# An eight-core fused encoder: expert shares of two images spread by DMA, column tiles for the router and some products, and a new written-out order and bank table

## The chip, the cores and the metric

The kernel runs on all 8 cores of one Trainium2 chip. Each core handles 4 of the 32 images and the cores exchange nothing. The metric is device time in microseconds of the slowest core, as the median of several runs. A profile is one execution, read on its slowest core; it numbers time from that core's first instruction.

## The reference, cut to what matters

```
h = patches(x) @ W.T + b                  # 28*28 patches of 8*8 -> 784 tokens of 64 features
h = concatenate([h, txt])                 # 816 tokens of 64 features per image
n = layernorm(h)
Q, K, V = n @ Wq + bq, n @ Wk + bk, n @ Wv + bv
h = h + softmax(Q @ K.T / 8) @ V          # one head, 816 x 816 scores per image
n = layernorm(h)
rh = relu(n @ router_w1 + router_b1)      # 32 hidden features
p = softmax(rh @ router_w2 + router_b2)   # 6 experts
top_w, top_i = top_k(p, 2); r = softmax(top_w)
e = relu(relu(n @ w1 + b1) @ w2 + b2) @ w3 + b3      # all six experts, 64 -> 64 -> 64 -> 64
h = h + sum over the two chosen experts of r * e
```

## The kernel before

The 816 tokens of an image lie in two layouts. Token rows: 102 partitions times 8 groups of 64 features (`h1`, `xc`, `xn`); this is where layer norms, the division of the attention rows and the routing run. Turned: features on the partitions, and two halves of 408 tokens side by side on partitions 0 to 63 and 64 to 127 (`x1`, `x2`, `shifted`, `act1`, `scaled`).

Per image `b`, in the names of the code, with the line that the profile shows for each:

- `embed` (TensorE, L884), sums and a layer norm on VectorE, ScalarE and GpSimd, `norm1_turned` (L894), `query` (L907).
- `scores(b, t)` for 7 tiles of 128 keys or queries (L920) gives only the row maximum: `row_maximum` (VectorE, L1668). GpSimd makes a diagonal of it, `shift(b, h)` (L930) spreads it, and ScalarE copies it to `shifted` (L1380).
- `scores_t(b, n)` for 6 units (L940) forms the shifted scores; `exps` (ScalarE, L1388) takes their exponential; `attend(b, t)` for 6 tiles (L954) accumulates in the bank `blend`. The last 48 tokens of two images are handled together in `last_scores` (L967) and `attend_last` (L980). `attn(b)` (L993) applies the value weights, `attn_rows` (VectorE, L1677 and L1682) divides.
- `norm2_turned` (L1003), `router` (L1012), `routed_high` (ScalarE, L1423) and `routed_low` (VectorE, L1691), which split the router's hidden features in a rounded part and a remainder, `logits` (L1022), `read_logits` (L1706, L1710) and 20 steps `route(b, k)` on VectorE. They end in the weights `wts` of 6 experts, rounded and remainder in `wts_parts`.
- `weights_turned(b)` (L1030) transposes these; `masked_shares(b)` (VectorE, L1806) copies them into `shares_t`, masked by tile; `spread_shares(b, q)` for the three expert pairs `q` (L1041) multiplies by a 0/1 matrix `pick_w`, so that each token's share stands on all 64 feature partitions of its expert; `spread_copy(b, q)` (ScalarE, L1438) copies that into `spread`.
- `hidden1` (L1054), `relu1` (ScalarE, L1461), `hidden2` (L1066), `scale_pair(b, q)` (VectorE, L1827), which takes the second ReLU and multiplies by `spread`, and `expert_out` (L1089), each for three pairs; `expert_bias` (L1077); then `moe_copy` and `moe` add the two halves, `back` (L1101) returns to token rows, `add_moe` adds, and SyncE stores.

The four images are software-pipelined. The order of every engine is written out by hand as a list of such calls, and the table `BANK_USES` gives each use of PSUM its bank; a use waits for the readers of what stood in its banks before. Nothing is reordered by a scheduler, so an instruction that waits holds up all that stands behind it on its engine.

TensorE's products have four shapes on the array: 128 rows by 128 columns, 64 by 128 (`scores`, `scores_t`, `query`), 128 by 64 (`attend`) and 64 by 64 (`hidden1`, `hidden2`, `expert_out`, `last_scores`). Products on disjoint parts of the array run beside each other. The calls `wake(0, n)` are products of zeros in bfloat16 whose result nobody reads.

Of `scores_t` the weights are a slice of `x1` of 64 partitions and 128 tokens:

```
mm = pe.matmul(bank(u, k)[:, 0:HALF], x1[rows, b % RING, t * P:(t + 1) * P],
               side(shifted[rows, b % 2, :], h), start=True, stop=True)
```

Of the kernel before, what the change touches and what calls it, by code (L numbers as in the profile page):

```python
# [58 lines left out]

UNITS = tuple(((2 * k, h), (2 * k + 1, h)) for h in range(2) for k in range(NT // 2))  # L60
# [38 lines left out]
def width(t):  # L99
# [7 lines left out]
    (0, ("wake", 0), 7, 1),  # L107
    (0, ("wake", 1), 0, 1),
    (0, ("wake", 2), 7, 1),
    (0, ("wake", 3), 0, 1),  # L110
    (0, ("wake", 4), 7, 1),
    (0, ("wake", 5), 0, 1),
    (0, ("wake", 6), 4, 1),
    (0, ("embed", 0), 6, 1),
    (0, ("embed", 1), 2, 1),
    (0, ("wake", 7), 5, 1),
    (0, ("turned",), 7, 1),
    (0, ("wake", 9), 1, 1),
    (1, ("embed", 0), 4, 1),
    (0, ("expert_w",), 5, 1),  # L120
    (0, ("wake", 10), 1, 1),
    (0, ("wake", 11), 3, 1),
    (0, ("norm1", 0), 7, 1),
    (0, ("wake", 12), 3, 1),
    (0, ("score_w",), 1, 1),
    (0, ("norm1", 1), 0, 1),
    (0, ("wake", 13), 3, 1),
    (2, ("embed", 0), 6, 1),
    (0, ("wake", 14), 3, 1),
    (0, ("query",), 0, 2),  # L130
    (0, ("first_w",), 4, 1),
    (0, ("wake", 15), 3, 1),
    (0, ("scores", 0), 6, 2),
    (0, ("scores", 1), 2, 2),
    (3, ("embed", 0), 5, 1),
    (0, ("scores", 2), 6, 2),
    (1, ("norm1", 0), 4, 1),
    (0, ("scores", 3), 2, 2),
    (0, ("wake", 8), 5, 1),
    (0, ("scores", 4), 6, 2),  # L140
    (0, ("scores", 5), 2, 2),
    (1, ("query",), 4, 2),
    (0, ("scores", 6), 6, 2),
    (0, ("shift", 0), 0, 1),
    (0, ("scores_t", 0), 2, 2),
    (0, ("scores_t", 1), 6, 2),
    (0, ("shift", 1), 1, 1),
    (1, ("scores", 0), 2, 2),
    (0, ("scores_t", 2), 6, 2),
    (1, ("scores", 1), 2, 2),  # L150
    (0, ("scores_t", 3), 0, 2),
    (0, ("scores_t", 4), 6, 2),
    (1, ("scores", 2), 2, 2),
    (0, ("blend",), 0, 1),
    (1, ("scores", 3), 1, 2),
    (0, ("scores_t", 5), 6, 2),
    (1, ("scores", 4), 2, 2),
    (1, ("scores", 5), 6, 2),
    (1, ("shift", 0), 4, 1),
    (1, ("scores", 6), 2, 2),  # L160
    (1, ("scores_t", 0), 6, 2),
    (1, ("scores_t", 1), 2, 2),
    (1, ("shift", 1), 5, 1),
    (2, ("norm1", 0), 1, 1),
    (0, ("last_scores",), 5, 2),
    (1, ("scores_t", 2), 3, 2),
    (1, ("scores_t", 3), 1, 2),
    (1, ("blend",), 5, 1),
    (2, ("query",), 6, 2),
# [139 lines left out]
def encoder_kernel(nc, patches_in, text_in, embed_in, early_in, query_in, first_in, late_in, out):  # L309
    ctx = ExitStack()  # L310
    with ctx:
# [313 lines left out]
        def _(pool):  # L625
# [90 lines left out]
            def round1(b):  # L716
                round_x1(pool, b)
# [1347 lines left out]
```

## Time and profile before

| | us |
|---|---|
| median of 3 runs | 135.45 (135.12 to 136.65) |
| the profiled execution, its time | 134.27 |
| its span on the slowest core (core 0) | 132.5 |
| spans of the other cores | 131.4 to 132.2 |
| TensorE busy | 118.7 (90%) |
| VectorE busy | 90.4 (68%) |
| ScalarE busy | 74.0 (56%) |
| GpSimd busy | 51.9 (39%) |

The span runs from the first to the last instruction of the slowest core, and the execution's time is 1.8 us longer. The busy time of TensorE counts a product until its last result is out, while the next is already streaming; so the distance between the starts of two groups, and not their durations, tells what a group occupies of the engine.

### The profile page before, as it was taken

What the parts mean: (1) busy time and instruction counts of PE and PEld (TensorE: products, weight loads), DVE (VectorE), ACT (ScalarE), POOL (GpSimd) and SP (SyncE); (2) the same over time, 40 slices, a digit from 0 to 9 for tenths busy, and PEclk for the clock granted to TensorE, in tenths of its full rate; (3) what the DMA queues carried; (4) which work ended last, traced back from release to release, by engine and by line L of the source; (5) the groups of instructions that cost most, each with busy time, mean ns of one, the idle gap of its engine ahead of it and who ended that gap; (6) DMA issues with size and microseconds to landing.
All of it is one profiled execution on the core that took longest, in us unless ns stands there. A gap on an engine that the chain in (4) does not pass through costs nothing.

```text
span 132.5 us, 2404 instructions; the slowest of 8 cores (131.4 to 132.5 us)
## 1 busy us (share of the span) xinstructions
PE 118.7 (90%) x801; PEld 57.6 (44%) x802; DVE 90.4 (68%) x212; ACT 74.0 (56%) x127; POOL 51.9 (39%) x83
## 2 busy tenths in 40 slices
PE   6797887999999989998999999999989999999920
PEld 2355453344342544654344354356454654544310
DVE  0198699476800598767989149768999898968440
ACT  3144974874299292478433954578848755635100
POOL 5027588988858629950643006250040000000000
PEclk9999999999999999999999999999999999999996
DMA  3981323000022320000000000000000110010012
GB/s 117 170 263 26 80 62 85 8 0 0 5 63 63 71 63 0 0 0 0 5 0 0 0 0 5 0 0 0 0 5 0 23 42 5 0 46 17 5 36 90
DMA packets 8971, 4.48 MB, mean 34 GB/s; under 512 B 7164, under 2 KB 8457, under 8 KB 8956
## 3 DMA queue, kind: packets, MB, share of 16 engines
q1 hardware_dynamic: 8664, 4.11, 12.8%
q10 hardware_dynamic: 296, 0.23, 0.8%
q8 instruction: 7, 0.11, 0.4%
q14 instruction: 4, 0.03, 0.1%
HBM read 2.66 MB, written 1.67 MB: 33 GB/s over the span
## 4 chain that ended last, share of the span: by engine, by line
PE 45%; DVE 6%; issue 1%; ACT 1%; DVEq 0%; ACTq 0%
PE work L954 7%; PE work L1054 7%; PE work L1066 7%; PE work L1089 6%; PE work L940 5%; PE work L1041 3%; DVE first_rows L1827 3%; PE work L1012 2%; PE work L993 2%; PE work L920 1%; PE work L1003 1%; DVE h L1845 1%; DVE minus_max L1668 1%; PE work L1022 1%; PE work L980 1%
## 5 line engine op out<-in xcount | busy, mean ns | idle before, releaser
L1668 DVE TENSOR_REDUCE minus_max<-work 128x1 f32<-128x816 f32 (+1 forms) x28 | 27.2, 1001 | 7.0 <-PE work L920 6.8
L1388 ACT ACTIVATE probs<-work 128x816 f32<-128x816 f32 x24 | 19.7, 848 | 13.4 <-PE work L940 13.3
L643 POOL TENSOR_TENSOR rstd<-var,minus_half 102x8 f32<-102x8 f32 (+1 forms) x9 | 13.6, 1513 | 21.9 <-DVE var L1640 21.8
L940 PE MATMUL work<-shifted,x 64*128 64x408 f32 x96 | 20.8, 531 | 1.0 <-ACT shifted L1380 0.6
L954 PE MATMUL work<-probs,keys 128*64 128x408 f32 x96 | 19.3, 519 | 0.1
L1827 DVE SCALAR_TENSOR_TENSOR first_rows<-work,minus_b,spread 128x408 f32<-128x408 f32 x24 | 14.1, 637 | 3.1 <-PE work L1066 2.1
L920 PE MATMUL work<-x_hi,query_hi 64*128 64x408 f32 x56 | 12.1, 448 | 1.9 <-DVE minus_max L1668 1.1
L633 POOL TENSOR_TENSOR max_diag<-early,minus_max 128x256 fp32r<-128x256 f32 (+1 forms) x16 | 8.3, 524 | 12.0 <-DVE minus_max L1668 7.2
L1438 ACT ACTIVATE spread<-work 128x816 f32<-128x816 f32 x12 | 10.0, 848 | 4.0 <-PE work L1041 4.0
L940 PEld LDWEIGHTS work<-shifted,x 64*128 64x128 f32 x96 | 8.3, 185 | 8.7 <-issue 5.9
L1461 ACT ACTIVATE act<-work 128x816 f32<-128x816 f32 x12 | 10.0, 850 | 3.5 <-PE work L1054 3.3
L1066 PE MATMUL work<-act,late 64*64 64x408 f32 x96 | 10.6, 516 | 0.6 <-DVE first_rows L1827 0.6
L920 PEld LDWEIGHTS work<-x_hi,query_hi 64*128 64x128 f32 x56 | 5.5, 183 | 11.8 <-issue 10.8
L1054 PE MATMUL work<-x,expert_w 64*64 64x408 f32 x96 | 10.3, 509 | 0.0
L1089 PE MATMUL work<-first_rows,late 64*64 64x408 f32 x48 | 9.8, 509 | 0.0
L1089 PE MATMUL work<-first_rows,other 64*64 64x408 f32 x48 | 9.7, 509 | 0.0
L954 PEld LDWEIGHTS work<-probs,keys 128*64 128x64 f32 x96 | 5.9, 136 | 7.9 <-issue 7.5
L1364 ACT ACTIVATE x<-work 64x408 f32<-64x408 f32 (+1 forms) x16 | 7.4, 462 | 0.6 <-PE work L894 0.3
L563 POOL TENSOR_TENSOR h<-xc,h 102x512 f32<-102x512 f32 x3 | 3.8, 1266 | 9.5 <-DVE xc L1682 9.5
L1041 PE MATMUL work<-shares_t,pick_w 112*128 112x408 f32 x24 | 7.4, 401 | 0.0
L837 PE MATMUL work<-idle_w 128*128 128x512 bf16 x15 | 6.0, 497 | 1.2 <-DVE idle_w L1848 1.2
L1677 DVE RECIPROCAL inv_sum<-work 102x8 f32<-102x8 f32 x4 | 0.8, 208 | 9.1 <-PE work L993 9.1
(139 smaller groups left out, 194.1 us busy)
## 6 DMA issues: line engine op xcount, KB each, us to landing
key_rows<-first_rows SPq DMA_DIRECT2D x8, 102.0 KB
keys<-key_rows SPq DMA_DIRECT2D x4, 192.0 KB, 2.4
out<-h SPq DMA_DIRECT2D x3, 204.0 KB
late<-in_late SPq DMA_DIRECT2D x1, 409.5 KB, 6.9
patches<-in_patches SPq DMA_DIRECT2D x1, 392.0 KB, 6.1
out<-h SPq DMA_DIRECT2D x2, 102.0 KB
patches<-in_patches SPq DMA_DIRECT2D x2, 98.0 KB, 3.3
patches<-in_patches SPq DMA_DIRECT2D x1, 196.0 KB, 5.2
```

The lines of the kernel that those rows point to most:

```text
L643: pool.tensor_tensor(into, values, tokens_of(minus_half[:, :], b, k, p), ALU.pow).then_inc(rstd_ready[k][b], 1)
L920: mm = pe.matmul(bank(u, h)[:, 0:HALF], query_hi[rows, b % 2, t * P:(t + 1) * P], side(x1_hi[rows, b % 2, :], h), start=True, stop=True)
L940: mm = pe.matmul(bank(u, k)[:, 0:HALF], x1[rows, b % RING, t * P:(t + 1) * P], side(shifted[rows, b % 2, :], h), start=True, stop=True)
L954: mm = pe.matmul(part(u)[rows], keys[:, b % RING, t, :], side(probs[:, b % 2, t, :], h), start=(t == 0 and b % 2 == 0), stop=(t == WHOLE_T ...
L1041: mm = pe.matmul(bank(u, j)[:, 0:HALF], pick_w[0:PAIRED, q, j].rearrange("p c f -> p (c f)"), shares_t[0:PAIRED, b % 2].rearrange("p t r - ...
L1054: mm = pe.matmul(bank(u, h)[HALVES[j], 0:HALF], expert_w[rows, e * D:(e + 1) * D], x2[rows, b % RING, :], start=True, stop=True)
L1066: mm = pe.matmul(bank(u, j)[HALVES[c], 0:HALF], w2[rows, q, HALVES[j]], act1[rows, b % 2, q, c ^ j, :], start=True, stop=True)
L1089: mm = pe.matmul(bank(u, c)[HALVES[c ^ j], 0:HALF], out_w[rows, q, :], scaled[rows, 2 * q + j, :], start=(c == 1 and q == 0), stop=(q == P ...
L1388: act.activation(probs[:, b % 2, t:t2 + 1, h * HALF:(h + 1) * HALF], pair(u), ACT.Exp, scale=SCALE).then_inc(read[u.bank], 1)
L1438: act.activation(spread[:, b % 2, q, :, :], pair(u), ACT.Copy).then_inc(read[u.bank], 1)
L1668: dve.tensor_reduce(minus_max[0:n, b, t:t + 1], pair(u)[0:n], AX.XY, ALU.max, negate=True).then_inc(read[u.bank], 1)
L1827: last = dve.scalar_tensor_tensor(out=scaled[:, e, :], in0=bank(u, j)[:, 0:HALF], scalar=minus_b2[:, q, j:j + 1], in1=spread[:, b % 2, q, ...
```

## The change

Five things change.

1. For the images in `SENT = (0, 1)` the expert shares no longer go through `spread_shares` and `spread_copy`. `weights_turned` makes a second transposition of `wts`, `shares_copy` on VectorE copies it into SBUF, SyncE writes it to the DRAM tensor `share_rows` and reads it back in 6 DMAs per image, each with a source that is repeated over 64 partitions, straight into `spread`. `scale_pair` waits for those DMAs. Images 2 and 3 keep the products.
2. The router's first product becomes two column tiles of 64 over 204 tokens each, without the split in rounded part and remainder; `logits` is 2 products instead of 4 (or 4 tiled ones); `routed_low` and one of the two additions of `read_logits` are gone, and `prepare_router2` moves from GpSimd to ScalarE.
3. Some `scores_t`, `attn` and `logits` calls take their weights in two column tiles of at most 64 (`TILED`).
4. Of 16 `wake` products 6 are left, and none stands ahead of the first `embed`.
5. The orders of all engines and the bank table are new.

```diff
-            (0, ("wake", 0), 7, 1),
+            (0, ("embed", 0), 5, 1),
...
+SENT = (0, 1)
+def column_tiles(m, tiled):
+    return (slice(0, D), slice(D, m)) if tiled else (slice(0, m),)
...
+            def send_shares(b):
+                sp.wait_ge(shares_copied, SENT.index(b) + 1)
+                sp.dma_start(share_rows[SENT.index(b)].rearrange("e (g r) -> (e g) r", g=G), share_copy[:, :]
+                             ).then_inc(shares_stored, 16)
+            def load_shares(b):
+                sp.wait_ge(shares_stored, 16 * (SENT.index(b) + 1))
...
+                by_pair = share_rows[SENT.index(b)].rearrange("(q j) (h n) -> q (j h) n", j=2, h=2)
+                for q in range(PAIRS):
+                    for rows, blocks in ((HALVES[0], slice(0, 4, 3)), (HALVES[1], slice(1, 3))):
+                        sp.dma_start(spread[rows, b % 2, q, :, :],
+                                     by_pair[q, blocks, :].unsqueeze(0).broadcast_to([D, 2, HALF])
+                                     ).then_inc(spread_loaded[b][q], 16)
...
                 turn_keys(3)
+            send_shares(0)
+            load_shares(0)
+            send_shares(1)
+            load_shares(1)
                 store(0, 0)
...
-            def scores_t(b, n):
+            def scores_t(b, n, tiled=False):
-                    mm = pe.matmul(bank(u, k)[:, 0:HALF], x1[rows, b % RING, t * P:(t + 1) * P],
-                                   side(shifted[rows, b % 2, :], h), start=True, stop=True)
+                    for m in column_tiles(P, tiled):
+                        mm = pe.matmul(bank(u, k)[m, 0:HALF], x1[rows, b % RING, t * P:(t + 1) * P][:, m],
+                                       side(shifted[rows, b % 2, :], h), start=True, stop=True)
...
-                pe.matmul(bank(u)[:, 0:HALF], router_w[:, :], x2[:, b % RING, :], start=True, stop=True
-                          ).then_inc(filled, 1)
+                tokens = x2[:, b % RING, :].rearrange("p (r c n) -> p r c n", c=2, n=ROWS)
+                for c, m in enumerate(HALVES):
+                    mm = pe.matmul(bank(u)[m, 0:2 * ROWS].rearrange("p (r n) -> p r n", r=2), router_w[:, :],
+                                   tokens[:, :, c, :], start=True, stop=True)
...
-                for t in range(TT):
-                    mm = pe.matmul(bank(u)[0:ROWS, t * n:(t + 1) * n], routed[:, t * ROWS:(t + 1) * ROWS],
-                                   router2[:, :, :].rearrange("p k e -> p (k e)"), start=True, stop=True)
+                for r in range(2):
+                    for m in column_tiles(ROWS, tiled):
+                        mm = pe.matmul(bank(u)[m, r * n:(r + 1) * n], routed[:, r * ROWS:(r + 1) * ROWS][:, m],
+                                       router2[:, :, :].rearrange("p k e -> p (k e)"), start=True, stop=True)
...
+                if b in SENT:
+                    mm = pe.transpose(bank(u)[0:SHARES, ROWS:2 * ROWS], wts[:, :, :, :].rearrange("p e h t -> p (e h t)"),
+                                      ident[0:ROWS, 0:ROWS])
...
+            def shares_copy(b):
+                if SENT.index(b):
+                    dve.wait_ge(shares_stored, 16 * SENT.index(b))
+                wait_filled(dve, use(b, "weights"))
+                dve.tensor_copy(share_copy[:, :], bank(use(b, "weights"))[0:SHARES, ROWS:2 * ROWS]
+                                ).then_inc(shares_copied, 1)
...
-                wait_read(dve, use(b, "spread", q))
+                if b in SENT:
+                    dve.wait_ge(spread_loaded[b][q], 32)
+                else:
+                    wait_read(dve, use(b, "spread", q))
```

Three places of the new order matter below. The first is TensorE at image 0's first `shift` (`max_diag,all_ones`). The products with `x,score_w` are `query(1)`, those with `x_hi,query_hi` are `scores`, those with `shifted,x` are `scores_t`. Before:

```order
L920 MATMUL work<-x_hi,query_hi 128x408 x4
L907 MATMUL work<-x,score_w 128x408 x2
L920 MATMUL work<-x_hi,query_hi 128x408 x2
L930 MATMUL work<-max_diag,all_ones 128x408
L940 MATMUL work<-shifted,x 128x408 x4
```

and in the changed kernel:

```order
L934 MATMUL work<-x_hi,query_hi 128x408 x4
L944 MATMUL work<-max_diag,all_ones 128x408
L921 MATMUL work<-x,score_w 128x408 x2
L955 MATMUL work<-shifted,x 128x408 x4
L944 MATMUL work<-max_diag,all_ones 128x408
```

`query(1)` has moved from ahead of image 0's last `scores` tile to behind the first `shift`.

The second is TensorE at the end of the attention of image 3, up to the products behind `attn(3)` (the second `value_w,blend_t` row). `probs,keys` is `attend(3, ...)`, `shares_t,pick_w` is `spread_shares`, `act,late` is `hidden2`, `x,expert_w` is `hidden1`, `early,wts_parts` and `early,wts` are `weights_turned`. Before:

```order
L940 MATMUL work<-shifted,x 128x408 x6
L954 MATMUL work<-probs,keys 64x408 x12
L1041 MATMUL work<-shares_t,pick_w 128x408 x2
L1066 MATMUL work<-act,late 64x408 x4
L1054 MATMUL work<-x,expert_w 64x408 x8
L1003 MATMUL work<-early,xn 128x102 x4
L993 MATMUL work<-value_w,blend_t 102x130 x4
L1041 MATMUL work<-shares_t,pick_w 128x408 x2
L1012 MATMUL work<-x,router_w 128x408
```

and in the changed kernel:

```order
L969 MATMUL work<-probs,keys 64x408 x4
L1091 MATMUL work<-act,late 64x408 x4
L955 MATMUL work<-shifted,x 64x408 x4
L841 MATMUL work<-late 48x64 x6
L969 MATMUL work<-probs,keys 64x408 x8
L1091 MATMUL work<-act,late 64x408 x4
L1079 MATMUL work<-x,expert_w 64x408 x4
L1010 MATMUL work<-value_w,blend_t 102x130 x4
L1020 MATMUL work<-early,xn 128x102 x4
L1051 MATMUL work<-early,wts_parts 112x102
L1055 MATMUL work<-early,wts 48x102
L1031 MATMUL work<-x,router_w 64x204 x2
```

The products with `shares_t,pick_w` are gone here, two `hidden2` pairs of image 0 now stand ahead of `attn(3)`, and the turning of image 1's weights follows `norm2_turned(2)`.

The third is VectorE behind image 0's weights (`wts_parts` is made there; `xc<-work,inv_sum` is `attn_rows(2)`, `first_rows<-work,minus_b,spread` is `scale_pair`). In the changed kernel the copy of the shares stands here, ahead of most of image 1's routing:

```order
L1722 TENSOR_REDUCE best<-lg 102x8
L1725 TENSOR_TENSOR below<-lg,best 102x8x6
L1728 SCALAR_TENSOR_TENSOR first_key<-below,late 102x48
L1803 COPY share_copy<-work 48x102
L1732 TENSOR_REDUCE top_key<-first_key 102x8
```

where before the masked copy alone stood:

```order
L1706 TENSOR_TENSOR lg_hi<-work,late 102x48
L1710 TENSOR_TENSOR lg<-lg_hi,work 102x48
L1721 TENSOR_REDUCE best<-lg 102x8
L1806 TENSOR_TENSOR shares_t<-work,row_of_tile 112x408
L1724 TENSOR_TENSOR below<-lg,best 102x8x6
```

The first `scale_pair`, which waits for the loaded shares, stands 17 rows behind the copy in the changed kernel.

## Rows read from the trace of the kernel before

**Rows 1.** The page: busy time and share of the span; then tenths and rates in 40 slices.
```profile
PE 118.7 (90%) x801; PEld 57.6 (44%) x802; DVE 90.4 (68%) x212; ACT 74.0 (56%) x127; POOL 51.9 (39%) x83
PEclk9999999999999999999999999999999999999996
GB/s 117 170 263 26 80 62 85 8 0 0 5 63 63 71 63 0 0 0 0 5 0 0 0 0 5 0 0 0 0 5 0 23 42 5 0 46 17 5 36 90
```

**Rows 2.** Chain that ended last: start, us, what; its shares first.
```profile
PE 45%; DVE 6%; issue 1%; ACT 1%; DVEq 0%; ACTq 0%
...
105.81 0.69 PE work L1054 x8
...
122.82 2.27 PE work L1089 x24
...
127.06 0.33 DVEq L311
```

**Rows 3.** In order of time (start, us): GpSimd's second diagonal, then TensorE.
```profile
20.11 0.61 POOL L633 TENSOR_TENSOR max_diag<-early,minus_max 128x256 fp32r<-128x256 f32 x1 [0.65 <-DVE minus_max L1668]
...
20.56 0.96 PE L907 MATMUL work<-x,score_w 64*128 64x408 f32 x4
21.03 0.67 PE L920 MATMUL work<-x_hi,query_hi 64*128 64x408 f32 x2
21.63 0.46 PE L930 MATMUL work<-max_diag,all_ones 128*128 128x408 f32 x1
22.73 1.64 PE L940 MATMUL work<-shifted,x 64*128 64x408 f32 x8 [0.65 <-ACT shifted L1380]
```

**Rows 4.** TensorE in order of time, where shapes alternate.
```profile
33.06 0.91 PE L954 MATMUL work<-probs,keys 128*64 128x408 f32 x4
33.89 0.45 PE L920 MATMUL work<-x_hi,query_hi 64*128 64x408 f32 x2
34.27 0.91 PE L954 MATMUL work<-probs,keys 128*64 128x408 f32 x4
35.11 1.64 PE L940 MATMUL work<-shifted,x 64*128 64x408 f32 x8
```

**Rows 5.** Groups by line and shape: count, busy us, mean ns, idle before.
```profile
L1041 PE MATMUL work<-shares_t,pick_w 112*128 112x408 f32 x24 | 7.4, 401 | 0.0
L1012 PE MATMUL work<-x,router_w 128*128 128x408 f32 x8 | 3.5, 514 | 0.0
L1438 ACT ACTIVATE spread<-work 128x816 f32<-128x816 f32 x12 | 10.0, 848 | 4.0 <-PE work L1041 4.0
L1691 DVE SCALAR_TENSOR_TENSOR routed<-work,routed 64x408 fp32r<-64x408 f32 x4 | 2.3, 585 | 1.1 <-ACT routed L1423 1.1
```

**Rows 6.** VectorE in order of time behind `attn(3)`, and a last `scale_pair`.
```profile
90.12 0.21 DVE L1677 RECIPROCAL inv_sum<-work 102x8 f32<-102x8 f32 x1 [0.42 <-PE work L993]
...
109.15 0.21 DVE L1724 TENSOR_TENSOR below<-lg,best 102x48 f32<-102x48 f32 x1
109.39 0.21 DVE L1727 SCALAR_TENSOR_TENSOR first_key<-below,late 102x48 f32<-102x48 f32 x1
...
122.88 1.19 DVE L1827 SCALAR_TENSOR_TENSOR first_rows<-work,minus_b,spread 128x408 f32<-128x408 f32 x2 [0.63 <-PE work L1066]
```

**Rows 7.** Busy us of each engine in the stretch behind `attn(3)`, and granted clock.
```profile
90.10:124.10 34.00, 33.38 (x305) 16.81 (x304) 29.98 (x85) 20.45 (x31) 1.64 (x1) 1.00 0.05 13
```

**Rows 8.** DMAs: size, and us from issue to landing.
```profile
patches<-in_patches SPq DMA_DIRECT2D x1, 392.0 KB, 6.1
raw_b<-in_late SPq DMA_DIRECT2D x2, 12.0 KB, 2.9
```

**Rows 9.** The opening, in order of time.
```profile
1.18 3.15 PE L837 MATMUL work<-idle_w 128*128 128x512 bf16 x7 [1.18 <-DVE idle_w L1848]
4.14 0.63 PE L884 MATMUL work<-embed_w,patches 128*98 128x128 f32 x4
...
6.41 0.42 DVE L1607 TENSOR_REDUCE total<-h 102x4 f32<-102x256 f32 x1 [1.08 <-DMA h<-in_text]
```

More of the change, by code:

```diff
@@ L143 @@
+    (0, ("expert_w",), 4, 1),
+    (0, ("scores", 0), 2, 2),
+    (0, ("scores", 1), 5, 2),
+    (3, ("embed", 0), 4, 1),
+    (0, ("scores", 2), 2, 2),
+    (1, ("norm1", 0), 7, 1),
+    (0, ("scores", 3), 4, 2),
+    (0, ("scores", 4), 2, 2),
+    (0, ("wake", 5), 6, 1),
+    (0, ("scores", 5), 4, 2),
     (0, ("scores", 6), 6, 2),
     (0, ("shift", 0), 0, 1),
-    (0, ("scores_t", 0), 2, 2),
+    (1, ("query",), 2, 2),
+    (0, ("scores_t", 0), 4, 2),
     (0, ("scores_t", 1), 6, 2),
     (0, ("shift", 1), 1, 1),
-    (1, ("scores", 0), 2, 2),
+    (1, ("scores", 0), 4, 2),
@@ new lines @@
+    (1, ("scores_t", 1), 5, 2),
+    (1, ("scores_t", 2), 0, 2),
+    (0, ("last_scores",), 3, 2),
+    (2, ("norm1", 0), 2, 1),
+    (1, ("blend",), 3, 1),
+    (1, ("scores_t", 3), 4, 2),
+    (0, ("attn",), 6, 2),
+    (1, ("scores_t", 4), 1, 2),
+    (2, ("query",), 4, 2),
+    (2, ("scores", 0), 1, 2),
+    (2, ("scores", 1), 6, 2),
+    (1, ("scores_t", 5), 0, 2),
+    (2, ("scores", 2), 6, 2),
+    (3, ("norm1", 0), 2, 1),
+    (2, ("scores", 3), 0, 2),
+    (2, ("scores", 4), 6, 2),
+    (0, ("norm2",), 0, 1),
@@ new lines @@
+    (0, ("hidden1", 2), 5, 2),
+    (3, ("attn",), 2, 2),
+    (2, ("norm2",), 4, 1),
+    (1, ("weights",), 0, 1),
+    (2, ("router",), 2, 1),
+    (1, ("hidden1", 0), 3, 2),
+    (0, ("moe",), 6, 2),
+    (2, ("logits",), 2, 1),
+    (1, ("hidden1", 1), 4, 2),
+    (0, ("hidden2", 2), 0, 2),
+    (1, ("hidden1", 2), 2, 2),
+    (2, ("hidden1", 0), 0, 2),
+    (1, ("hidden2", 0), 4, 2),
+    (2, ("hidden1", 1), 2, 2),
+    (2, ("hidden1", 2), 0, 2),
+    (3, ("norm2",), 6, 1),
+    (2, ("weights",), 7, 1),
@@ L1183, in _ @@
+            norm1_turned(3, 0)
             scores(2, 3)
-            attend(1, 3)
             scores(2, 4)
-            scores(2, 5)
             attend(1, 4)
             attend(1, 5)
+            norm2_turned(0)
+            shift(2, 0)
+            scores(2, 5)
+            router(0)
+            attn(1, TILED)
+            logits(0, TILED)
+            scores_t(2, 0, TILED)
             scores(2, 6)
-            norm2_turned(0)
-            attn(1)
-            shift(2, 0)
-            router(0)
+            query(3)
@@ L1233, in _ @@
+            scores_t(3, 3, TILED)
+            attend_last(1)
+            scores_t(3, 4, TILED)
+            attn(2, TILED)
             attend(3, 0)
             attend(3, 1)
+            hidden2(0, 0)
+            scores_t(3, 5, TILED)
+            prepare_bias(0)
             attend(3, 2)
@@ L1934, in _ @@
+            masked_shares(0)
+            route(1, 9)
+            attn_rows(2)
+            routes(1, range(10, 15))
+            total2(2)
+            subtract2(2)
+            scale_pair(0, 0)
+            route(1, 15)
+            variance2(2)
+            routes(1, range(16, 21))
+            prepare_bias(0)
+            scale_pair(0, 1)
             attn_rows(3)
+            shares_copy(1)
             residual(3)
+            total2(3)
             masked_shares(1)
-            routed_low(2)
```

678 lines of the change are left out of this document (288 added, 390 removed).

## The prediction

> **What bounds the kernel now.** I read the page first. TensorE is busy 90% of the span and no other engine over 68% [rows 1]. The chain of waits that ended last is TensorE's own products for 45% of the span and VectorE for 6%, with almost nothing that waits for nothing [rows 2]. So from the first row shift on (21.63 us, [rows 3]) to the last `expert_out` (122.82 + 2.27 = 125.09, [rows 2]) the time is what TensorE's queue takes, plus the places where it waits. The order of time shows what a group occupies: start to start. Eight records of a 64 by 64 product (four products of 408 columns, in four corners of the array) take 0.69 us [rows 2]; so do four products, eight records, of `scores_t`, `attend`, `hidden2` or `expert_out` with their shape beside them, since disjoint parts run together. Where the shape changes something comes on top: one `attend` (0.68 of streaming) begins at 33.06 and the next group at 33.89, 0.83 later, and the `scores` pair there (408 columns in one pass, 0.17) takes 0.38 [rows 4]. A change of shape thus costs 0.15 to 0.21, I take 0.18, and the order of before has about 69 of them behind the first row shift. Two stages follow from `attn(3)`, after which VectorE starts at 90.12 [rows 6]: the attention up to it, 68.5 us from 21.63, and the expert stage, 125.09 - 90.12 = 35.0 us. In that last one VectorE is busy 30.0 of 34.0 us [rows 7], so it is the second limit. After the last product 7.4 us of adding and storing follow in the span, which the change leaves as they are.
>
> **The opening, up to the first row shift.** A chain of DMA, VectorE and ScalarE runs here, and the removed `wake` products lie beside it at cost nothing in both directions, if the clock stays (below). At its end `shift(0, 0)` starts at 21.63 behind `query(1)` (20.56) and `scores(0, 6)` (21.03) [rows 3]. What it needs is GpSimd's second diagonal, done at 20.11 + 0.61 = 20.72. Now `query(1)` stands behind it, and the last `scores` tile has banks that no waiting row maximum holds. So it starts at about 20.8: **-0.8**. GpSimd's next diagonals also move ahead of its rounding of image 1 and come earlier by as much, so the second shift keeps the gain. Bounds: 0 if something in the new order of norm and copy steps adds what this saves; -1.1 at best, the distance from 20.56 to 21.63.
>
> **The attention, from the first row shift to `attn(3)`.** I add up the products between these two points in both orders. Out: `spread_shares(0, 0)` 2 products of 408 columns in one pass, 0.34; two routers, each 0.68 before and 0.34 now, 0.68; two logits, about 0.12 each; `norm2_turned(2)` 0.34, which goes behind `attn(3)`. In: `query(1)` 0.68, `hidden2(0, 1)` 0.68, the second transposition 0.1. Together -0.2. Changes of shape: 53 before, 49 now, 4 x 0.18 = 0.7. That is **-0.9**. `query(1)` now streams where TensorE idled 0.65 waiting for ScalarE's first shifted half [rows 3]: **-0.65**. The remaining waits of this stage, 68.5 less 61.8 of products and changes = 6.7 before, I leave as large. That is the softest term: a new order may remove 2 of them or add 2. A tiled `scores_t` has the shape of `hidden1`, four products in 0.69 [rows 2], which is what two of 128 columns take, so tiling costs 0; `attend` shows the same for two column tiles over 128 rows [rows 4], which covers `attn`. The upper bound, no overlap of the halves, would double 16 groups of 0.68, and those two rows exclude it. What tiling can give is a cheaper neighbour, and between `attend` and a tiled product the rows still change: no row shows such a change to be free, and I count each at 0.18. The Trainium skill, "TensorEngine Tiling (Array Packing)", section "Key Properties", says that a change of tiling mode drains the engine; the trace agrees with 0.15 to 0.21 us, for changes of rows, columns or both.
>
> **The expert stage, from `attn(3)` to the last `expert_out`.** Out: five `spread_shares` calls of 0.34, two routers' 0.68, `hidden2(0, 1)` 0.68 already done, two logits; in: `norm2_turned(2)`. Products and changes fall from 32.9 to 29.9. They do not bound the stage alone, so I laid the two new queues beside each other, with 0.68 for a group, 0.85 for a ScalarE copy [rows 5], 1.15 for a `scale_pair` and 0.24 for a routing step [rows 6], and 0.6 for a masked copy (0.585 for 408 columns of another VectorE step, [rows 5]). Counted from the end of `attn(3)`: TensorE reaches `expert_out(0, 2)` at 6.4 and waits to 7.05 for `scale_pair(0, 2)`, behind which stood image 2's logits; `weights_turned(2)` is free at 11.3, about when TensorE comes; `expert_bias(1)` takes the banks of `hidden2(1, 2)` and waits from 14.6 to 15.4 for `scale_pair(1, 2)`; `expert_out(1, 0)` ends at 17.3, `expert_out(2, 2)` at 25.2, `hidden2(3, 2)` at 30.6, and the last `expert_out` waits for `scale_pair(3, 2)` to 32.15 and ends at 32.85. Before it was 35.0: **-2.2** of the 3.0 that the products would give. VectorE loses two `routed_low` (2 x 0.585, [rows 5]), two additions and `scale_pair(0, 1)`, and gains a copy of 0.25. ScalarE loses six spread copies of 0.85 [rows 5], which gives nothing itself; it frees banks. Bounds: 0 to -3.0.
>
> **The DMAs of the shares.** VectorE copies the shares of image 0 about 1.1 us after `weights_turned(0)`; the store is 12-KB-like, 2.9 us to landing [rows 8], plus 0.4 of issue. Then 6 loads of 64 x 816 x 4 bytes = 209 KB, 1.25 MB per image. The rows give two rates: 263 GB/s in a slice of the opening, when 392 KB took 6.1 us beside other loads, and 62 to 85 GB/s in slices where the key rows go out and back [rows 1, 8]. The pieces here are 1632 bytes, like the patches' 1568, so I take about 250. Per pair 418 KB, 1.7 us: the three pairs land some 8, 9.5 and 11 us after `weights_turned(0)`. `scale_pair(0, 0)` comes behind `attn_rows(2)` and two more steps, about 10 us after it, `(0, 1)` 13, `(0, 2)` 20. For image 1 the pairs land at about 8, 9.7 and 11.4 after `attn(3)` and are wanted at 11.3, 13.1 and 14.2. Hidden, with 2 us to spare. SyncE's stores of results stand behind these issues, but the first is due later than all of them.
>
> **The sum.** -0.8 - 0.9 - 0.65 - 2.2 = -4.55. The profiled execution took 134.27 with a span of 132.5, so it would take 129.7. The median of the runs is 1.18 above it: 135.45 - 4.55 = **130.9 us**.
>
> **Rivals.**
> (a) The new order waits more than the old. The queues are tied to each other at every bank, and behind `attn(3)` VectorE is left with some 27.5 us of work for 32.9; each hold-up there goes through to the end. For it: 30.0 of 34.0 busy [rows 7]; against it: my laying out of the queues shows only three short waits. If the gain of the expert stage is lost and the attention waits 0.5 more: 130.9 + 2.2 + 0.5 = 133.6. Chance 0.25.
> (b) The clock. The seven products that open the queue take 2.96 us from 1.18 to 4.14, 0.42 each for 512 columns [rows 9], which is 1.2 GHz, and from there the granted clock is full to the end of the work [rows 1]. They are gone from that place, and ten of sixteen are gone altogether. The rest of the opening then streams at the lower level until TensorE has been busy: `embed` twice as long is hidden, since VectorE waits until 6.41 for the text [rows 9]; but if the level stays low past the first scores, a transposition (0.17), `query` (0.68), a scores pair (0.17) and the shift (0.17) double on the path, 1.2 us, and some products behind them 0.6: 130.9 + 1.8 = 132.7. Against it: from about 4 us on embeds, four wakes, the next embed and two weight products follow closely. Chance 0.1. The Trainium skill, "TensorE: Matmul & The Clock Gate", section "The HAM clock gate", says that the throttled level is the default and activity releases it, which speaks against taking the wakes away; this trace agrees in that the first products ran at 1.2 GHz and the later ones at 2.4.
> (c) The loads are late, and the kernel is slower. If a source that 64 partitions repeat, on all 8 cores, comes at the 85 GB/s of the key rows, a pair takes 4.9 us. Then `scale_pair(0, 1)` waits 2.7 us, and of image 1 the second and third wait 3 and 2, with VectorE's whole queue behind them: 130.9 + 7.7 = 138.6. It begins to cost at about 160 GB/s, where the last pair of image 1 lands at 14.2 behind `attn(3)`. For it: nothing in the trace shows such a load. Chance 0.12.
> (d) The attention loses waits as well, 2 of its 6.7: 128.9. Chance 0.08.
>
> **How the numbers follow.** The forecast has 0.45, (a) 0.25, (b) 0.1, (c) 0.12, (d) 0.08. A measurement of this kernel tells a change from none at about 1%, 134.1 to 136.8. Faster: the forecast, half of (a), most of (b), (d): 0.45 + 0.13 + 0.08 + 0.08 = 0.74. Same: a third of (a), a little of (b): 0.11. Slower: (c) and the worst of (a): 0.15. The range goes from 128.6, which takes in (d), to 135.4, where (a) with two more microseconds of waits ends; what is left out is (c) and little more.
>
> **What would show it.** The first row shift at about 20.8; `attn(3)` at 87.7 where it was 90.1; 32.9 us from there to the end of the last `expert_out`; the spread loads landing at 200 GB/s or more; no wait of VectorE's for a DMA ahead of a `scale_pair`; the granted clock full from some 8 us on. The forecast is wrong if VectorE waits for the loads, if TensorE's idle time in the attention grows by over 2 us, or if the opening is longer by a microsecond.

## The result, and the profile after

| | before | after |
|---|---|---|
| median of the runs, us | 135.3 | 130.45 (four runs, 130.21 to 134.94) |
| ratio, 95% interval | | 0.967 (0.961 to 0.973) |
| profiled execution, us | 134.27 | 130.41 |
| its span on the slowest core | 132.5 (core 0) | 128.6 (core 4) |
| TensorE / VectorE / ScalarE busy | 118.7 / 90.4 / 74.0 | 112.8 / 87.6 / 68.6 |

The change makes the kernel 3.3% faster by the ratio. The medians differ by 4.8 us and the two profiled executions by 3.9, where 4.55 was forecast (130.9). That the forecast lies between them is in part luck, because two of its steps missed in opposite directions: the attention stage gave more than forecast, and on some cores the clock took 1.6 us back. (The chips of the later experiments granted some or most cores 0.81 of the clock for a part of most executions, the kernel before included, so those are read by the stages defined below, on cores whose clock stays full in the stages that are compared, and not by the times of whole runs.)

The page's lines that answer to [rows 1] and [rows 2], busy time, granted clock and traffic in 40 slices, then the chain that ended last:

```profile
PE 112.8 (88%) x881; PEld 55.8 (43%) x882; DVE 87.6 (68%) x206; ACT 68.6 (53%) x123; POOL 52.3 (41%) x82
...
PEclk9999997699999999999999999999999999999997
...
GB/s 78 198 282 46 84 41 78 27 0 0 5 0 65 73 65 65 0 5 0 0 0 0 0 11 113 238 39 5 10 233 158 3 18 47 5 0 0 65 41 89
...
PE 70%; ACT 6%; DVE 6%; POOL 5%; issue 5%; DMA 3%; ACTq 1%; DVEq 0%; POOLq 0%
```

TensorE has 70% of the chain, against 45% before, but the two figures cover different lengths: before, the chain was followed back only to 58.11 us, and its shares add up to 53%. From there to the end the pieces of TensorE are 86% of it before and 91% after, so TensorE leads in both. The two new humps of traffic, 113 and 238 GB/s, then 233 and 158, are the loads of the shares. And the granted clock has a dent in the seventh and eighth slice, 19 to 26 us, that the page before does not have. The spans and mean clocks of the eight cores:

```profile
core 0: 126.6 us, clock 0.992
core 1: 126.5 us, clock 0.990
core 2: 127.0 us, clock 0.990
core 3: 128.3 us, clock 0.980
core 4: 128.6 us, clock 0.980
core 5: 127.0 us, clock 0.993
core 6: 127.0 us, clock 0.986
core 7: 126.8 us, clock 0.990
```

Two cores, 3 and 4, are 1.3 to 2.1 us longer than the six others, and these set the time. From 21 to 24 us, core 4, then core 0: the length of the stretch, the busy time of TensorE, its weight loads, VectorE, ScalarE and GpSimd with the records in it, and then the granted clock (the column ahead of the last two):

```profile
21.00:24.00 3.00, 3.00 (x11) 1.64 (x12) 1.78 (x3) 1.36 (x2) 2.19 (x7) 0.52 0.34 75
```

```profile
21.00:24.00 3.00, 2.77 (x15) 1.15 (x11) 1.53 (x3) 2.62 (x5) 2.61 (x8) 1.00 0.35 75
```

Core 4 streams at 0.52 of full speed there, about 1.2 GHz, and passes 11 matmul records where core 0 passes 15. TensorE's rows around the first row shift (L944), core 4, then core 0 (start, duration, line, operation, count, and in brackets the idle time before it and what ended it):

```profile
19.59 0.45 PE L934 MATMUL work<-x_hi,query_hi 64*128 64x408 f32 x2 [0.59 <-DVE minus_max L1680]
20.25 0.46 PE L934 MATMUL work<-x_hi,query_hi 64*128 64x408 f32 x2 [0.20 <-ACT x L1373]
20.63 0.46 PE L944 MATMUL work<-max_diag,all_ones 128*128 128x408 f32 x1
21.02 1.67 PE L921 MATMUL work<-x,score_w 64*128 64x408 f32 x4
22.47 2.57 PE L955 MATMUL work<-shifted,x 64*128 64x408 f32 x8
24.97 0.45 PE L944 MATMUL work<-max_diag,all_ones 128*128 128x408 f32 x1
```

```profile
19.81 0.45 PE L934 MATMUL work<-x_hi,query_hi 64*128 64x408 f32 x2 [0.20 <-ACT x L1373]
20.19 0.46 PE L944 MATMUL work<-max_diag,all_ones 128*128 128x408 f32 x1
20.57 0.96 PE L921 MATMUL work<-x,score_w 64*128 64x408 f32 x4
21.36 1.57 PE L955 MATMUL work<-shifted,x 64*128 64x408 f32 x8
22.86 0.45 PE L944 MATMUL work<-max_diag,all_ones 128*128 128x408 f32 x1
```

`query(1)` (L921) takes 1.45 us from start to start on core 4 and the next eight records 2.50; on core 0 they take 0.79 and 1.50. Ahead of it stood short `scores` products with gaps between them. How busy TensorE was just before does not tell which core falls. These are its busy time and granted clock from 18 to 21 us on cores 4 and 3, which fell, and on cores 2 and 0, which did not:

```profile
18.00:21.00 3.00, 2.05 (x10) 1.00 0.31 70
18.00:21.00 3.00, 2.37 (x12) 0.99 0.31 70
18.00:21.00 3.00, 2.05 (x11) 1.00 0.30 70
18.00:21.00 3.00, 2.42 (x10) 1.00 0.27 62
```

The rows by which the stages are measured, answering to [rows 6]: VectorE's `inv_sum` after `attn(3)`, then the longest wait of VectorE in the expert stage, core 4:

```profile
88.62 0.21 DVE L1689 RECIPROCAL inv_sum<-work 102x8 f32<-102x8 f32 x1 [0.52 <-PE work L1010]
...
116.13 1.19 DVE L1840 SCALAR_TENSOR_TENSOR first_rows<-work,minus_b,spread 128x408 f32<-128x408 f32 x2 [1.73 <-ACT spread L1455]
```

and ScalarE's last `moe` copy, which follows on the last `expert_out`:

```profile
121.25 0.57 ACT L1471 ACTIVATE patches<-work 128x204 f32<-128x204 f32 x2 [3.73 <-PE work L1114]
```

Stages by core: **A** from the first row shift to that `inv_sum`, **E** from there to the last `moe` copy. In these two kernels, at the same clock, they agree from core to core within 0.03 us of their middle, so they resolve what a run's time cannot.

| | first row shift | A | E | A + E |
|---|---|---|---|---|
| before, all 8 cores | 20.64 to 21.63, median 21.05 | 68.49 | 35.00 | 103.5 |
| after, cores with the full clock | 20.19 to 20.67, median 20.56 | 66.39 | 32.64 | 99.0 |
| after, cores 3 and 4 | 20.46 and 20.63 | 67.99 | 32.64 | 100.6 |

The slowest core: 1.0 us earlier at the first shift (21.63 to 20.63), 4.5 less in A + E, 1.6 more by the clock, together 3.9, which is the span's 132.5 to 128.6. Without the clock's loss it would be 5.5, more than the forecast.

The loads of the shares: SyncE's rows on core 4, and how long a load took to land:

```profile
74.55 0.31 SPq L609 DMA_DIRECT2D share_rows<-share_copy  x1
76.98 3.87 SPq L621 DMA_DIRECT2D spread<-share_rows  x6
89.74 0.32 SPq L609 DMA_DIRECT2D share_rows<-share_copy  x1
91.54 3.83 SPq L621 DMA_DIRECT2D spread<-share_rows  x6
```

```profile
DMA to landing us min/median/max: 3.7/4.6/5.4
```

No `scale_pair` waits for one. The closest on the eight cores is image 0's first pair, which landed 0.95 to 2.0 us before it was wanted; the third pair of image 1 landed 1.9 to 2.4 us before.

### The profile page after: what moved, and what is told of

It is laid out like the page before. It is cut to its first block, busy times and chain, and to the rows that moved or that the text cites. A ratio compares the mean times of both kernels' runs of the same rounds, so it can differ in the third digit from the quotient of the medians.

```text
span 128.6 us, 2561 instructions; the slowest of 8 cores (126.5 to 128.6 us)
## 1 busy us (share of the span) xinstructions
PE 112.8 (88%) x881; PEld 55.8 (43%) x882; DVE 87.6 (68%) x206; ACT 68.6 (53%) x123; POOL 52.3 (41%) x82
## 4 chain that ended last, share of the span: by engine, by line
PE 70%; ACT 6%; DVE 6%; POOL 5%; issue 5%; DMA 3%; ACTq 1%; DVEq 0%; POOLq 0%
PE work L955 14%; PE work L969 14%; PE work L1091 7%; PE work L1079 7%; PE work L1114 7%; PE work L934 5%; DMA h<-in_text 3%; ACT x L1373 3%; PE work L1010 2%; POOL rstd L665 2%; PE work L1102 2%; PE work L921 2%; PE work L944 2%; PE work L1066 1%; ACT probs L1397 1%
## 5 line engine op out<-in xcount | busy, mean ns | idle before, releaser
L955 PE MATMUL work<-shifted,x 64*64 64x408 f32 (+1 forms) x160 | 21.6, 532 | 0.4 <-ACT probs L1397 0.3
L665 POOL TENSOR_TENSOR rstd<-var,minus_half 102x8 f32<-102x8 f32 (+1 forms) x9 | 14.1, 1572 | 14.8 <-DVE var L1652 14.7
L955 PEld LDWEIGHTS work<-shifted,x 64*64 64x64 f32 (+1 forms) x160 | 7.5, 149 | 10.1 <-issue 9.6
L969 PEld LDWEIGHTS work<-probs,keys 128*64 128x64 f32 x96 | 7.1, 136 | 6.5 <-issue 5.8
L898 PE MATMUL work<-embed_w,patches 128*98 128x128 f32 x32 | 5.3, 318 | 3.9 <-DMA embed_w<-in_embed 3.9
L1652 DVE TENSOR_REDUCE var<-sq 102x8 f32<-102x520 f32 (+1 forms) x9 | 5.6, 626 | 3.0 <-ACT sq L1360 3.0
L1619 DVE TENSOR_REDUCE total<-h 102x8 f32<-102x512 f32 (+1 forms) x9 | 5.6, 621 | 2.0 <-POOL h L562 1.7
```

The source lines that it names most:

```text
L665: pool.tensor_tensor(into, values, tokens_of(minus_half[:, :], b, k, p), ALU.pow).then_inc(rstd_ready[k][b], 1)
L955: mm = pe.matmul(bank(u, k)[m, 0:HALF], x1[rows, b % RING, t * P:(t + 1) * P][:, m], side(shifted[rows, b % 2, :], h), start=True, stop=True)
L969: mm = pe.matmul(part(u)[rows], keys[:, b % RING, t, :], side(probs[:, b % 2, t, :], h), start=(t == 0 and b % 2 == 0), stop=(t == WHOLE_T ...
```

## The experiments

All are read by the stages A and E. In the expectations of `old_order_router` and in one of the two splits quoted for `more_tensor`, the boundary was read 0.24 us late (at VectorE's next row); the sums A + E are the same.

**The four combinations of old order and parts.** First the shares alone, in the order and with the banks of the kernel before:

```diff
-            spread_shares(0, 0)
-            spread_copy(0, 0)
...
+            send_shares(0)
+            load_shares(0)
+            send_shares(1)
+            load_shares(1)
...
+            shares_copy(0)
```

> The kernel before with one part of the change: the shares of images 0 and 1 by DMA. Router, order, banks and wakes stay as before. Theory: six spread_shares calls of 0.34 us leave TensorE, one ahead of attn(3) and five behind it, with one change of shape fewer: attention stage 68.49 - 0.34 - 0.2 = 67.95 us, expert stage 35.0 - 1.7 = 33.3 us, time 133.2 us. Rival 1 (VectorE is the limit there, busy 30 of 34 us): the expert stage keeps at least 34.3 us and the time is 134.2 us or more. Rival 2 (the loads' traffic disturbs, or they are late): VectorE waits for a DMA ahead of scale_pair(0,0), which the old order wants 9.6 us after the weights are turned; time 135.3 us or more.

Measured (three cores with the full clock): A 68.1, E 35.19, together 103.31, against 103.49. So 0.2 us for 2 us of products, as the first rival said; the expert stage itself is no shorter. TensorE's own rows show where they went (core 4):

```profile
92.21 0.50 PE L1048 MATMUL work<-router,routed 128*102 128x24 f32 x4 [0.40 <-DVE routed L1709]
...
96.54 0.92 PE L1096 MATMUL work<-act,late 64*64 64x408 f32 x8 [0.92 <-DVE first_rows L1857]
```

TensorE now waits 0.40 for `routed_low` and 0.92 for a `scale_pair`; it comes earlier to VectorE's results, which come no earlier. No `scale_pair` waits for a load. The other part alone, the router:

```diff
-                pe.matmul(bank(u)[:, 0:HALF], router_w[:, :], x2[:, b % RING, :], start=True, stop=True
-                          ).then_inc(filled, 1)
+                tokens = x2[:, b % RING, :].rearrange("p (r c n) -> p r c n", c=2, n=ROWS)
+                for c, m in enumerate(HALVES):
+                    mm = pe.matmul(bank(u)[m, 0:2 * ROWS].rearrange("p (r n) -> p r n", r=2), router_w[:, :],
+                                   tokens[:, :, c, :], start=True, stop=True)
+                mm.then_inc(filled, 1)
...
-            routed_low(0)
```

> The kernel before with one part of the change: the router in two column tiles without the rounded part and remainder (routed_low gone, one addition of read_logits less), shares by products, old order, banks and wakes. Lengths are compared on cores whose clock stays full, from the first row shift to VectorE's inv_sum after attn(3) and from there to the last moe copy: before 68.49 + 35.0 = 103.5 us, with the shares by DMA alone 68.36 + 34.95 = 103.3, with both 68.15 to 68.39 + 33.69 = 101.8 to 102.1. Theory (VectorE's queue bounds the expert stage of the old order, so what leaves VectorE counts and what leaves TensorE does not): two routed_low of 0.585 and the additions go there, expert stage 33.7 us, both together 102.0 us, nearly as with both parts. Rival (TensorE bounds it and the two parts only help together): expert stage 34.5 us or more.

Measured on all eight cores: A 68.21, E 34.36, together 102.57, so -0.9. Both parts, old order:

> The functions of the changed kernel (shares of images 0 and 1 by DMA, the router in two column tiles) in the order and with the banks of the kernel before, no tiled scores_t or attn, all sixteen wakes. Theory (the products that are gone give their streaming and the order gives the rest): opening as before, the first row shift at 21.6 us on the core that is slowest; attention stage shorter by spread_shares(0,0), two routers at half their streaming and two logits (0.34 + 0.68 + 0.24) and longer by three more changes of shape (0.5): 67.7 us instead of 68.49; expert stage shorter by five spread_shares (1.7), two routers (0.7) and two logits (0.24) and longer by four changes (0.7): 33.1 us instead of 35.0; time 132.6 us (132 to 133.2). No wait of VectorE for a share DMA: a pair is wanted 9.6 us after its weights are turned at the earliest, and landed 8.5 us after. Rival 1 (the new order is all of it): the stages stay within 0.4 us of 68.49 and 35.0, time over 134.3 us. Rival 2 (VectorE bounds the expert stage in the old order): 34 us or more for it, time 133.6 us.

Measured (two cores): A 67.91 and 68.15, E 33.93, together 101.84 and 102.08, so -1.4 to -1.65; the forecast of 33.1 for E was too low by 0.8. With VectorE relieved by the router, the shares are worth 0.5 to 0.7 instead of 0.2. The new order with its tiles then takes off another 2.8 to 3.0. The tiles are 1.4 of that (next experiment); the other 1.4 to 1.7 are the order and the banks, and no run takes them apart.

**The tiles.**

```diff
-TILED = True
+TILED = False
```

> The changed kernel with the scores_t, attn and logits calls that are tiled in columns put back to one tile of up to 128 columns; everything else stays. Theory (the tiles make a product's neighbour of the same shape and nothing else): by the call list the stage from the first row shift to attn(3) then has 53 changes of shape instead of 48, so it takes 5 x 0.18 = 0.9 us more, 67.3 us on the cores whose clock does not drop, and the expert stage stays at 32.64 us; the time is 131.3 us. Rival 1 (the changes from rows to columns are as dear with the tiles as without, since TensorE waits at those places anyway): both stages within 0.15 us of the changed kernel's, time 130.4 us. Rival 2 (halving the width costs something in each of the 20 calls): the stage is shorter without the tiles by 0.5 us or more.

Measured on seven cores: A 67.77, E 32.64, together 100.41. The tiles are worth 1.4 us, all in A: the theory's direction, with half as much again. Where it comes from: TensorE's rows of the stretch with image 3's `scores_t`, without the tiles (core 4), then in the changed kernel (core 0):

```profile
72.41 1.64 PE L955 MATMUL work<-shifted,x 64*128 64x408 f32 x8
73.98 0.92 PE L982 MATMUL work<-shifted,x 64*64 64x408 f32 x8
74.83 1.64 PE L955 MATMUL work<-shifted,x 64*128 64x408 f32 x8
76.40 0.92 PE L995 MATMUL work<-last_probs,last_keys 48*64 48x408 f32 x8
77.25 0.95 PE L955 MATMUL work<-shifted,x 64*128 64x408 f32 x4
78.13 1.13 PE L1010 MATMUL work<-value_w,blend_t 128*102 128x130 f32 x8
79.19 1.59 PE L969 MATMUL work<-probs,keys 128*64 128x408 f32 x8
```

```profile
71.44 1.60 PE L955 MATMUL work<-shifted,x 64*64 64x408 f32 x16
72.83 0.89 PE L982 MATMUL work<-shifted,x 64*64 64x408 f32 x8
73.52 1.58 PE L955 MATMUL work<-shifted,x 64*64 64x408 f32 x16
74.89 0.92 PE L995 MATMUL work<-last_probs,last_keys 48*64 48x408 f32 x8
75.73 0.92 PE L955 MATMUL work<-shifted,x 64*64 64x408 f32 x8
76.58 1.10 PE L1010 MATMUL work<-value_w,blend_t 128*64 128x130 f32 x16
77.50 1.55 PE L969 MATMUL work<-probs,keys 128*64 128x408 f32 x8
```

From the start of the first to that of the last it takes 6.78 us, and 6.06 with the tiles. All six borders between these groups are changes of shape without the tiles and one is with them: 0.72 over five, 0.14 each. Over this and the next stretch the calls have six changes less and take 1.0 us less. Earlier in the stage the tiles add one change in sum, and still 0.4 us is gained there; an added change beside a wait seems to cost nothing, though no run took those calls one by one. If that is so, counting all changes at 0.18 undervalued the tiles.

**Which engine bounds the new expert stage.** Eight products of zeros for TensorE, in four pairs of which the first is shown, or three more steps for VectorE:

```diff
...
+            wake(0, 20)
+            wake(0, 21)
             hidden1(1, 1)
...
```

```diff
+            def spend(k):
+                dve.tensor_tensor(spare[:, k, :], late[:, 0:HALF], late[:, 0:HALF], ALU.mult)
...
+            spend(0)
...
+            spend(1)
...
+            spend(2)
```

> The changed kernel with eight more products of zeros of 512 columns (0.21 us each, 1.7 us together) on TensorE in the expert stage, two each ahead of hidden1(1,1), hidden2(1,1), spread_shares(2,0) and expert_out(2,0), in banks that the next use takes anyway and where no change of shape is added. Lengths as before from the first row shift to inv_sum after attn(3) and from there to the last moe copy: 66.39 + 32.64 (or 66.63 + 32.40) = 99.03 us in the changed kernel. Theory (in the new order TensorE bounds this stage): 33.9 us or more for it, 100.3 to 100.7 together. Rival (VectorE bounds it here as well, and TensorE has room): 32.4 to 32.9 us, 99.1 to 99.3 together; then the products that the DMAs of the shares replaced were worth little in the new order either.

> The changed kernel with three more steps on VectorE in the expert stage, each a product of 128 x 408 elements of some 0.58 us (1.74 us together), behind norm2(3), masked_shares(2) and masked_shares(3). Theory (VectorE bounds the stage in the new order): 34.1 to 34.4 us for it instead of 32.64. Rival 1 (TensorE bounds it): under 33.1 us. Rival 2 (they share it, each for a part of the way): 33.3 to 33.9 us, here and with the eight products on TensorE alike.

Measured: with the products E is 34.24, +1.6 of the 1.7 added; with the steps 33.49, +0.85 of the 1.73 added (0.57 or 0.58 each). So at the four places where the products stand TensorE bounds the stage nearly all the way, and at the three places of the added steps VectorE bounds it about half.

**The shares of a third image by DMA.**

```diff
-SENT = (0, 1)
+SENT = (0, 1, 2)
...
```

> The changed kernel with the shares of image 2 by DMA too: three spread_shares and three spread_copy fewer, six loads of 204 KB more. In the changed kernel weights_turned(2) starts at 97.5 us (core 0) and scale_pair(2,0) to (2,2) at 104.75, 107.77 and 108.9, 7.3, 10.3 and 11.4 us later; for image 0 the loads were issued from 3.8 us after weights_turned on, 0.6 to 0.65 us apart, and landed 4.6 us after, so the three pairs landed about 9, 10.5 and 12 us after. Theory (the loads are late as soon as a pair is wanted under 9 us after its weights): VectorE waits 1.7 us for the first pair, little for the second and up to 0.6 for the third; expert stage 34 us (33.6 to 34.6) instead of 32.64, total 100.4. Rival (VectorE's queue has room ahead of it, and TensorE's three calls less, 1.0 us, give more): expert stage 31.6 to 32.6 us.

Measured on the six cores with the full clock throughout: A 66.4, E 32.66 to 33.52, together 99.05 to 99.92 against 99.03. On the two others, whose clock was full again in the expert stage, E is 33.56 and 33.92. So the loss is 0 to 1.3 us by the core, where 1.4 was forecast, and the slowest of them is in the forecast's range; no core gains. The loads landed unevenly from core to core (median 4.2 us on core 0, 5.1 on core 4). SyncE's issues on core 4, its time to landing, and VectorE's `scale_pair(2,2)`:

```profile
101.24 3.83 SPq L618 DMA_DIRECT2D spread<-share_rows  x6
```

```profile
DMA to landing us min/median/max: 3.3/5.1/6.5
```

```profile
110.77 1.19 DVE L1833 SCALAR_TENSOR_TENSOR first_rows<-work,minus_b,spread 128x408 f32<-128x408 f32 x2 [0.95 <-PE work L1050]
```

The releaser named (L1050, `weights_turned(3)`) was over at 109.84, and `hidden2(2,2)` before it. The load of the third pair, issued at 104.46, landed at 110.69, and the first `scale_pair` of the image likewise started at 106.00 behind a landing at 105.91. The three calls less on TensorE pay for such waits at best. Two images are as many as this order hides.

**The clock.** The changed kernel again, and with four more products of zeros in the opening:

```diff
...
             scores(0, 3)
+            wake(0, 6)
             scores(0, 4)
             wake(0, 5)
+            wake(0, 7)
             scores(0, 5)
+            wake(0, 8)
+            wake(0, 9)
             scores(0, 6)
```

> The changed kernel with four more products of zeros on TensorE, between image 0's scores(3) and scores(6), where it stands idle between short products. Theory (the granted clock): the two cores that were granted half the full clock between some 21 and 24 us and took 67.99 us from the first row shift to attn(3), where the other six took 66.39, did so because TensorE had been too idle ahead of it. With the four products no core drops; every core takes 66.4 us for that stage (66.2 to 66.7), the slowest core's span falls by 1.3 to 1.6 us, and the time is 128.9 to 129.2 us, some 1% below the changed kernel's 130.4. Rival 1 (the drop belongs to the two cores or their die, whatever TensorE does): one or two cores still take 68.0 us, and the time stays at 130.4 us. Rival 2 (the products stand in the way): the first row shift comes 0.2 to 0.8 us later on every core (0.21 us for each product of 512 columns at the full clock), and the gain is no more than half.

> The changed kernel unaltered, beside the two kernels with more products of zeros, on their chip. Expected as in its first runs: 130.2 to 130.5 us, 99.03 us from the first row shift to the last moe copy on most cores, and on one to three of eight cores the granted clock at about half between some 21 and 24 us, with 1.6 us more. Against the kernel before, 0.967. If no core drops in any profile or run here, the drop belongs to the chip of the first runs rather than to this kernel.

> The changed kernel with four more products of zeros between image 0's scores(3) and scores(6), a second time. Theory (they keep the clock up in the opening): no core drops between 20 and 27 us, all take 99.03 us from the first row shift to the last moe copy, and the time is 0.7 to 1.3% under the changed kernel's on the same chip, 129.0 to 129.6 us where that takes 130.4. Rival (one free core each that starts later sets the time anyway): within 0.3% of the changed kernel's.

> The changed kernel with four more products of zeros between image 0's scores(3) and scores(6), a third time, for its time against the kernel before. So far, of the cores whose clock did not stay at 0.81 for the later part, 24 of 75 had the drop near 21 us without the four products and 1 of 58 with them, and a core without the drop took 127.3 to 127.4 us with them and 126.9 to 127.0 without. Theory: the four products cost 0.3 us on every core and take 1.6 us off the slowest, so the ratio to the kernel before is 0.958 to 0.963 (129.6 to 130.3 us where that takes 135.3), against 0.967 for the changed kernel. Rival (the start of the cores, which differs by 1 us, and the 0.3 us take it back): 0.966 to 0.970.

The changed kernel dropped here as well, on cores 2 and 4 of its profile (granted 0.50 and 0.58 from 21 to 24 us, A longer by 1.56 and 1.25 us). Over the profiles of all kernels in the new order without the four products, 10 of 48 cores were granted under 0.9 in that stretch, and three more fell just before or behind it; in the old order with its sixteen `wake` products 1 of 32; with the four products 0 of 24. So the drop belongs to this order without the products, and not to a chip or a core. The executions without a profile show it less cleanly: a core that fell in its opening has a mean clock of 0.981 or less, and leaving out the cores at 0.81, such a mean stands on 25 of 76 cores of the changed kernel and still on 6 of 96 with the four products (3 of 60 before the third set, where its expectation counts 1 of 58).

What differs ahead of it is TensorE's work: in the six microseconds that end with the first row shift it is busy 5.3 us in the old order, 4.5 to 4.8 in the changed kernel, and 5.3 to 5.5 with the four products. Why one core of the changed kernel falls and its neighbour does not stays open.

With the products every core at the full clock takes 99.03 us in A + E. But their first row shift comes no earlier (medians of 20.9 to 21.2 us, against 20.6 and 20.9 without), and the span of such a core is 127.3 to 127.4 us by the median, where it is 126.9 to 127.0 without them. The one run of the last set whose cores all kept the clock took 130.21 us; its slowest core had its first row shift at 22.01:

```profile
core 0: 128.4 us, clock 0.995
core 1: 126.8 us, clock 0.987
core 2: 127.2 us, clock 0.986
```

That is the best time of the changed kernel as well (130.21). So it is shown that the products keep the clock up, and the forecast gain of 1% is not: 0.4 us on every core and the late start of one core take most of it back. No version beats the changed kernel by something that these runs can tell.

Five more products ahead of the first `embed`, with the four:

> The kernel with the four more products of zeros, and five more in front of the first embed (five because they end, at 0.42 us each from 1.18 us on, at about 3.3 us, when the first data lands at 3.3 to 3.9). Theory (the granted clock is at half in the opening until some 8 us without them, the first eight embed records took 1.8 us instead of 1.0, and this reaches the first row maximum): the first row shift comes 0.3 to 0.5 us earlier, median over the cores 20.2 us instead of 20.6 to 20.9, and the time falls by as much below the kernel with four. Rival (that part of the opening waits for the text and for VectorE anyway): first row shift within 0.15 us and the same time within 0.2%.

Measured: first row shift between 20.64 and 21.84 on five of the six cores whose clock stays full later on, no earlier than without them, and A + E 99.03, as the rival said. On two cores the clock fell earlier, between 9 and 21 us; one of these had its first row shift at 24.93 us and was still at 0.83 from 21 to 24. Over all executions 15 of 38 cores had the low mean clock, against 6 of 96 with the four products alone, so the five ahead of the first `embed` seem to have done harm here; why is open.

## Why the prediction was right or wrong

- **The opening, -0.8.** Measured -0.5 by the median of the cores, -1.0 between the two slowest cores, and about -0.2 on the chip of `untiled`, `sent_only` and `old_order_all` (medians of 20.87, against 21.05 and 21.10). The step is right in kind. A part of the 21.63 that it started from was the late start of core 0, whose neighbours stood at 20.64 to 21.40.
- **The attention, -1.55.** Measured -2.1. "Tiling costs 0" held, and the step that failed is what the tiles give: the term has four changes of shape fewer at 0.18 each, 0.7 us, while the tiles alone are worth 1.4 (the traces count 53 changes before, 48 after, 53 without the tiles). The products were added up as -0.2 where their terms give -0.14, which changes nothing. The two parts and the order give the other 0.7 (A is 67.77 without the tiles), less than the products and the filled gap would by themselves.
- **The expert stage, -2.2.** Measured -2.36, the forecast's size. The reason given for it was only half of the matter: the five `spread_shares` calls give nothing by themselves in the old order (E 35.19), the router 0.64, both 1.07, and the order the other 1.3. Of the three waits named only the last `expert_out`'s for its `scale_pair` shows (0.65 us; a wait of 0.32 ahead of `expert_out(2, 2)` was not named); the longest one of the stage, VectorE's 1.73 us for `spread_copy`, was not named.
- **The DMAs hidden, with 2 us to spare.** Right: no wait, 204 KB in 4.6 us with six under way, 233 and 238 GB/s in the fullest slices. Rival (c) did not come. The margin was right for image 1's third pair (1.9 to 2.4 us) and too large for image 0's first, which had 0.95 to 2.0. For image 2, wanted 7 to 11 us after its weights, the loads no longer paid.
- **"The granted clock full from some 8 us on"** was wrong, and it is the step that failed by most: +1.6 us on the cores that set the time. Rival (b) had the mechanism and a chance of 0.1, priced at 1.8 us for the opening, and argued away with the activity from 4 us on. It came later, at the first row shift, behind the row maxima that TensorE waits for. The Trainium skill, "TensorE: Matmul & The Clock Gate", section "The HAM clock gate", says that the throttled level is the default and activity releases it; the traces agree in the direction, with 10 of 48 cores under 0.9 in the new order and 0 of 24 once four products more filled its gaps.
- **Rival (a)**, more waits, did not come: the sum of both stages fell by 4.5 us, more than the 3.75 forecast. Of **(d)**'s 2 us beyond the forecast the attention showed 0.55, by the tiles and not by waits.

## What to carry to other kernels

Products taken off the busiest engine are worth only what its partner lets through: here six of them gave 0.2 us until the order and the router had relieved VectorE. Give neighbours on TensorE the same shape where it streams without a gap; a change that stands beside a wait seems to cost nothing. When products that nobody reads are taken out, look at every core's granted clock, not at the slowest core's alone: one core in five at half the clock sets the time of all.

## What the runs showed of the hardware

- A 64 x 816 load from a source that 64 partitions repeat (204 KB) takes SyncE 0.60 us to issue and, with six under way on each of eight cores, 3.7 to 5.4 us to land on core 4 and 3.3 to 6.4 over all cores.
- The stages of the changed kernel repeat within 0.03 us from core to core, run to run and chip to chip, as long as the clock is full; nearly all of the rest of the spread between cores is in the opening. Two runs are exceptions: with a third image by DMA E lies between 32.66 and 33.92, and the two full-clock cores of `old_order_all` differ by 0.23 us in A.
- The clock fell to half on single cores while their neighbours, with the same instructions and starts within 0.5 us, kept it.
